# Where VectorE scales a finished head group, and where the second normalisation is written, in a vision tower on eight cores

### What is the reference?

```python
h = tok(x)                                   # state-space kernel: 256 tokens of 256 features per image
h = concat([cls_tok, h])                     # 257 rows
xn = ln_w * norm(norm(h)) + ln_b
q, k, v = heads(xn @ Wq), heads(xn @ Wk), heads(xn @ Wv)     # 16 heads of 64
q, k = rmsnorm(q) * q_gamma * 8, rmsnorm(k) * k_gamma * 8
h = h + merge(softmax(q @ k.T) @ v) @ Wo
z = norm(h)                                  # the second normalisation
s = z @ Win + bin_                           # 256 -> 64
g = sum_i(relu(s * W1[:, i] + b1[:, i]) * W2[:, i]) + b2     # 16 terms, the gates
h = h + g @ Wout + bout
```

### Which lines change?

Six edits. (1) In its slot, VectorE scales a finished group right behind the maxima, ahead of the turned remainder. (2) The second normalisation goes from `h1` into `x` of the image, and TensorE transposes it from there. (3) GpSimd's bias addition from `h1` into `x` comes three slots later in its order, behind a wait for those transposes; the normalisation waits for it no more, and instead GpSimd waits for the normalisation right behind the inverse root; the next image's sum into `h1` waits for the bias addition. (4) Of the last image's output projection, two matmuls move from slot 3 to slot 2 and two from slot 5 to slot 3. (5) The `keep_clock` matmuls ahead of the transposes go from 4 to 2 in the first three images. (6) In the last image they go from 8 to 3.

```diff
 WO_PARTS = [{6: _wo[0:3], 7: _wo[3:8], 8: _wo[8:13], 9: _wo[13:]}] * (BATCHES - 1) + [
-    {1: _wo[0:6] + _wo[9:11], 3: _wo[11:13], 5: _wo[13:15] + _wo[6:9] + _wo[15:]}]
+    {1: _wo[0:6] + _wo[9:11], 2: _wo[11:13], 3: _wo[13:15], 5: _wo[6:9] + _wo[15:]}]
...
-SPARE_XT, SPARE_SCORES, SPARE_Z2, SPARE_LAST = 5, 5, [4] * (BATCHES - 1) + [8], 12
+SPARE_XT, SPARE_SCORES, SPARE_Z2, SPARE_LAST = 5, 5, [2] * (BATCHES - 1) + [3], 12
...
                     half_power(rstd2[:, :], mv2[:, :, 1], s["rstd2_ready"])
+                    wait(pool, s["z2_ready"], b, 1, 1)
+                if slot == NORM2_SLOTS[b.add] + 2:
+
+                    back.wait_ready(pool, b, "z2t")
                     pool.tensor_tensor(x[b.add][:, :, :], h1[:, :, :], wt.b_out[:, :].unsqueeze(1).to_broadcast([P, TT, DIM]),
                                        ALU.add).then_inc(s["hb_ready"], 1)
...
-                            last = tr(bank[:, (c * TT + t) * P:(c * TT + t + 1) * P], h1[:, t, c * P:(c + 1) * P],
+                            last = tr(bank[:, (c * TT + t) * P:(c * TT + t + 1) * P], x[b.add][:, t, c * P:(c + 1) * P],
                                       ident[:, :])
...
                 if not last:
                     max_and_bias(b, slot)
+                if slot == AV_LAG - 1 and started:
+                    output_group(b + -1, GROUPS - 1)
+                elif slot % 4 == (AV_LAG - 1) % 4 and slot > AV_LAG and not last:
+                    output_group(b, (slot - AV_LAG - 3) // 4)
                 if slot >= PT_LAG:
                     if not last:
                         copy_probs(b, slot - PT_LAG)
...
                 if slot == AV_LAG - 1 and started:
-                    output_group(b + -1, GROUPS - 1)
-
                     tt(pcls[:, :, :], ecls[:, :, :], rinv[:, :, :], ALU.mult).then_inc(s["pcls_ready"], 1)
-                elif slot % 4 == (AV_LAG - 1) % 4 and slot > AV_LAG and not last:
-                    output_group(b, (slot - AV_LAG - 3) // 4)
...
                     back.wait_ready(dve, b, "wo")
+                    if b.add:
+                        wait(dve, s["hb_ready"], b + -1, 1, 1)
                     bs.did(tt(h1[:, 0, :], output_bank(b, 0), x[b.add][:, 0, :], ALU.add))
...
                     wait(dve, s["rstd2_ready"], b, 1, 1)
-                    wait(dve, s["hb_ready"], b, 1, 1)
                     for t in range(TT):
-                        bs.did(ts(h1[:, t, :], h1[:, t, :], mv2[:, t, 0:1], rstd2[:, t:t + 1], ALU.subtract, ALU.mult))
+                        bs.did(ts(x[b.add][:, t, :], h1[:, t, :], mv2[:, t, 0:1], rstd2[:, t:t + 1], ALU.subtract, ALU.mult))
```

### Where does the old version spend its time?

One profiled execution on the slowest core, in us unless ns is written; L12 is line 12 of the kernel. 1 busy time (PEld: TensorE's weight loads), 2 busy tenths in 40 slices (PEclk: granted clock), 3 DMA queues, 4 the chain that ended last, 5 costly groups with the idle time before them and its releaser, 6 DMA issues.

```text
span 371.1 us, 8701 instructions; the slowest of 8 cores (368.0 to 371.2 us)
## 1 busy us (share of the span) xinstructions
PE 304.6 (82%) x3200; PEld 225.5 (61%) x3200; DVE 292.2 (79%) x868; ACT 238.3 (64%) x618; POOL 129.1 (35%) x114
## 2 busy tenths in 40 slices
PE   2695368798986899789889878988998999969875
PEld 1695353364663676567667556757766778846532
DVE  5799996653979878987796899799679997775366
ACT  5796362242976868857456897774698984585114
POOL 6599970353190430830343073034305301000020
PEclk9999999987999999999999999999999999989978
DMA  7991022630000000000000000000000000000000
GB/s 194 325 307 58 2 74 73 55 32 1 2 0 2 4 0 2 2 0 4 2 0 2 3 3 0 2 3 28 2 3 1 2 2 4 30 0 2 0 28 30
DMA packets 9105, 11.86 MB, mean 32 GB/s; under 512 B 4820, under 2 KB 7128, under 8 KB 8936
## 3 DMA queue, kind: packets, MB, share of 16 engines
q1 hardware_dynamic: 8920, 11.28, 11.4%
q10 hardware_dynamic: 144, 0.03, 0.0%
HBM read 9.21 MB, written 2.10 MB: 30 GB/s over the span
## 4 chain that ended last, share of the span: by engine, by line
PE 41%; DVE 23%; ACT 8%; issue 7%; POOL 2%; DVEq 0%; ACTq 0%; POOLq 0%
PE bank L1474 8%; PE bank L1545 5%; DVE i_scaled L1752 4%; PE bank L1420 4%; PE bank L1435 4%; PE bank L1497 4%; DVE i_pt L1767 3%; PE bank L1406 3%; PE bank L1488 3%; DVE i_g L1980 2%; DVE i_ss L1905 2%; ACT i_e L1620 2%; ACT turning L1715 1%; ACT i_pt L1636 1%; PE bank L1391 1%
## 5 line engine op out<-in xcount | busy, mean ns | idle before, releaser
L1620 ACT ACTIVATE i_e<-bank,i_nb,i_rq 128x256 f32<-128x256 f32 x128 | 71.4, 569 | 3.1 <-DVE i_scaled L1752 2.9
L1752 DVE TENSOR_SCALAR_CACHE_REDUCE i_scaled<-bank,i_nrq,i_nru 128x256 f32<-128x256 f32 x128 | 64.2, 538 | 0.8 <-PE bank L1406 0.8
L1636 ACT ACTIVATE i_pt<-bank 128x512 f16<-128x512 f32 x64 | 38.7, 604 | 28.2 <-PE bank L1420 28.2
L1767 DVE TENSOR_TENSOR i_pt<-bank,i_pt 128x512 f16<-128x512 f32 x64 | 44.0, 688 | 13.4 <-ACT i_pt L1636 13.0
L1474 PE MATMUL bank<-k_w,i_xnt 128*128 128x512 f16 x192 | 47.8, 387 | 6.5 <-DVE i_xnt L1842 5.2
L1435 PE MATMUL bank<-i_v,i_pt 128*128 128x64 f16 x768 | 33.6, 194 | 21.2 <-DVE i_pt L1767 15.3
L1358 POOL TENSOR_TENSOR i_rk<-i_ss,k_half 128x16 f32<-128x16 f32 x8 | 23.2, 2906 | 77.6 <-DVE i_ss L1910 77.6
L1435 PEld LDWEIGHTS bank<-i_v,i_pt 128*128 128x128 f16 x768 | 27.4, 99 | 35.3 <-DVE i_pt L1767 28.6
L1420 PE MATMUL bank<-k_consts,i_e 128*128 128x128 f32 x256 | 41.0, 283 | 0.0
L1358 POOL TENSOR_TENSOR i_rq<-i_ss,k_half 128x16 f32<-128x16 f32 x8 | 23.3, 2918 | 36.6 <-DVE i_ss L1854 36.6
L1474 PEld LDWEIGHTS bank<-k_w,i_xnt 128*128 128x128 f16 x192 | 18.4, 101 | 25.4 <-ACT i_ce L1684 4.9
(11 more groups left out here) (277 smaller groups left out, 660.6 us busy)
## 6 DMA issues: line engine op xcount, KB each, us to landing
k_w<-wkv SPq DMA_DIRECT2D x2, 1024.0 KB, 13.8
d_w_t<-wqk_t SPq DMA_DIRECT2D x1, 2048.0 KB, 21.2
k_w<-wq SPq DMA_DIRECT2D x1, 1024.0 KB, 9.6
k_wo<-wo SPq DMA_DIRECT2D x1, 1024.0 KB, 24.3
tokens<-turning SPq DMA_DIRECT2D x4, 256.0 KB, 2.3
out<-x_all SPq DMA_DIRECT2D x4, 256.0 KB, 2.1
x_all<-tokens SPq DMA_DIRECT2D x16, 48.0 KB
t_ct<-x SPq DMA_DIRECT2D x1, 512.0 KB, 6.8
```

Source lines behind the costliest of these rows:

```text
L1620: run(e[h % EXP_BUFS][:, t, :], score_bank(b, h)[:, t * SEQ:(t + 1) * SEQ], ACT.Exp, scale=rq[b.parity][:, t, h:h + 1], bias=nb[:, t, h:h ...
L1636: run(pt[h % 2][:, 0, :, :].rearrange("p k q -> p (k q)"), psum[TURN_BANK][:, :], ACT.Copy).then_inc(s["phi_ready"], 1)
L1752: ts(scaled[t][:, :], score_bank(b, h)[:, t * SEQ:(t + 1) * SEQ], nrq[:, t, h:h + 1], nru[:, t, h:h + 1], ALU.mult, ALU.min, accum_out=nb[ ...
L1767: tt(lo, psum[TURN_BANK][:, :], hi, ALU.subtract).then_inc(s["pt_copied"], 1)
```

### What were the times without the change?

| what | before |
|---|---|
| median of 3 runs (lowest to highest) | 373.29 us (373.16 to 373.35) |
| the profiled execution, time | 373.18 us |
| the profiled execution, span of the slowest core | 371.2 us |
| PE busy | 304.6 us, 82% |
| DVE busy | 292.2 us, 79% |
| ACT busy | 238.3 us, 64% |
| POOL busy | 129.1 us, 35% |
| chain that ended last, by engine | PE 41%, DVE 23%, ACT 8%, issue 7%, POOL 2% |

### Did it help?

The changed kernel takes 368.56 us (368.21 to 369.0, 4 runs) against 373.32 us (373.16 to 374.41) of the kernel before on the same chip, medians of four runs each: 4.8 us less. Forecast were 367.0 us, in a range from 363.8 to 370.4.

A forecast was written before the change was run, and what follows sets the result against it. TensorE is busiest (82%) but waits around the turned remainder; the tail is one chain through TensorE, VectorE and GpSimd. Terms 3.0 + 0.3 + 2.1 + 1.15 + 1.0 = 7.5 us, taken as 6.3: 367.0 us, range 363.8 to 370.4.

The forecast's parts named there:

- Images 0 and 1, normalisation released, dummy matmuls halved: Second normalisation, images 0 and 1: result about 1.8 us earlier, TensorE gains about 1.5 us, twice, 3.0 us.
- 0.3 for image 2: Image 2: a gain of one half microsecond at most, entered in the sum as 0.3 us.
- nobody would wait for GpSimd's later work: Images 0 and 1: GpSimd's key scaling ends about 0.5 us later, and no engine was expected to wait for it.
- The tail, transposes 2.1 us earlier by release and eight dummies made three: Last image: normalisation starts 1.46 us earlier, dummies shrink from 3.37 to 1.26 us, transposes come 2.1 us earlier.
- Half of the projection behind the last remainder: Tail: half of eight projection matmuls (2.32 us) moves ahead, filling TensorE's wait for the last remainder; 1.15 us.
- Group scaling ahead of the remainder: TensorE's 5.6 us of waits for scaled groups partly hidden, remainder up to 0.68 us later; counted 1.0 us.
- as the prediction feared: Strongest way to slower: later remainder holds TensorE 0.68 us in twelve groups, 8.2 us, about 378 us; slower 0.04.
- The flat 1.2 us: Taken off the 7.5 us sum, giving 6.3 us, for images' gain lost where VectorE or ScalarE becomes the limit.

### Why was the prediction right on the whole, and where its terms were off?

The kernel became 4.8 us faster (373.32 to 368.56 us); forecast were 6.3 us, out of terms that sum to 7.5. **The main cause is the release of the second normalisation**: VectorE no longer waits for GpSimd's bias addition, and GpSimd's key scaling no longer runs beside it. With this part alone put back, and all others kept, the kernel took 0.9960 of the time before (0.9934 to 0.9986) instead of 0.9867 (0.9845 to 0.9889), so about 3.5 us of the gain were gone, give or take 1.3 us. The same is seen in stretches of the trace: 1.66 us over the attention of images 1 to 3, and 1.7 us from there to the end. In the attention the new group order, put back alone, cost nearly as much, 1.42 us; what sets the release apart is the stretch to the end, where the order costs nothing, and the whole time.

- *Images 0 and 1, normalisation released, dummy matmuls halved: 3.0 us expected, and 0.3 for image 2.* The mechanism was right: the pair of operations fell from 2.09 us to 0.69 us and TensorE's transposes came without a wait. The two slots that hold the pair became 1.95 and 1.35 us shorter, 3.3 us in all. With only GpSimd's key scaling set beside it again, the pair took 1.41 us and 0.90 us of attention time were lost. The size was off, as part was lost again elsewhere: of the 2.84 us by which the attention of images 1 to 3 became shorter, the release, taken last, is worth 1.66 us. What failed is the statement that nobody would wait for GpSimd's later work: at its new place the bias addition meets a small subtraction of VectorE (0.65 us instead of 0.16), and the slot behind the pair became 0.50 us longer in each of the two images. In image 3 a gate term beside the key scaling took 0.99 us instead of 0.35 and VectorE's remainder of the queries ahead of it came 0.47 us late:

```profile
277.79 0.69 DVE L1872 TENSOR_TENSOR i_qt<-bank,i_qt 128x512 f16<-128x512 f32 x1 [0.47 <-ACT i_qt L1669]
278.40 0.99 DVE L1985 SCALAR_TENSOR_TENSOR i_g<-turning,k_cols,i_g 128x128 f32<-128x128 f32 x1
```

  Five slots there are 0.8 us longer (16.35 to 17.14 us), in every kernel of this study that had the release and in none without it. Why the remainder came late is not settled.
- *The tail, transposes 2.1 us earlier by release and eight dummies made three.* From the sum `h1` to the end of the transposes' copy, the median core went from 6.60 to 4.53 us: 2.07 us. That this meets the 2.1 us is in part luck: the term had TensorE busy with three dummies for 1.26 us, and they took 0.82 us, with a wait of 0.47 us for the normalisation behind them. And 0.46 us were given back right behind, where on seven of eight cores the products ran at the lower clock (1.13 us for eight matmuls instead of 0.66). With eight dummies put back into the changed kernel the end was no later, as they ran at the full clock (1.90 us for eight, not 3.4). So it was the release that paid, and the cut of the last image's dummies was worth nothing. The prediction had taken the 3.37 us of a stretch at the lower clock as the price of the dummies at any time.
- *Half of the projection behind the last remainder, 1.15 us.* The four matmuls that moved ahead cost 0.86 us at full clock (1.99 us for eight became 1.13 for four; the 2.32 us that the term came from was a core at a lower clock), and what remained waited 0.26 us for ScalarE's copy of the last turned group, from which the matmuls moved ahead had hidden it. From group scaling to the sum `h1` 6.17 us became 5.63: 0.54 us. The term missed that next wait. This part was not put back by itself, but with the dummies, the key scaling or the group order put back alone the stretch stayed at 5.63 us on all cores, and with the normalisation put back on six of eight.
- *Group scaling ahead of the remainder, 1.0 us.* With the old order put back alone, the attention of images 1 to 3 took 1.42 us more; the whole time (ratio 0.9894, 0.9855 to 0.9934) is not clear of the changed kernel's. The term was right in kind and about right in size: TensorE's waits for the scaled group (5.6 us in six places) vanished, those for the remainder rose from 15.1 to 20.2 us, as the prediction feared, and the sum fell by 0.5 us. Part of the 1.42 us is something else: in the old order the group waits behind the subtraction that the bias addition stretches to 1.25 us. Without the release, fewer dummies and the new order together brought 1.18 us, of which fewer dummies alone brought 0.44 us on the cores that kept their clock, so the order about 0.7 us.
- *The clock, which is no term of the prediction.* It did not decide the sign, but it costs time. With fewer dummies alone, and the normalisation as late as before, five of eight cores fell to half the clock in image 1's attention and the kernel was no faster (ratio 0.9994). Behind the release no core fell there, and the halved dummies of images 0 to 2 were worth 1.06 us.

What each part costs when it is put back alone (1.66, 1.42 and 1.06 us over the attention of images 1 to 3) is more than the 2.84 us that all bring together, so these are not shares of the gain. Fewer dummies (0.44 and 1.06 us) and the new order (0.7 and 1.42 us) are worth more with the release than without it. The flat 1.2 us that the prediction took off its sum covered a part of the losses without naming where they arose.

The stretches add up to the measured 4.8 us only roughly: 2.84 us over the three images' attention on every core, and from there to the end about 2.0 us on undisturbed cores (34.9 to 32.9 us) but 1.1 us on the median core (34.91 to 33.81), since five of eight cores after the change ran at a lower clock ahead of the last scaled group. Whether the change causes that is not shown; with one part or another put back, one to three cores did it.

### What carries over to other kernels?

When one engine's result waits for another engine's work on the same buffer, give the result a place of its own and put that work behind the readers; then look for what the moved work now runs beside. Price dummy matmuls by the clock that they will see, and cut them only after what TensorE waits for comes earlier: cut first, they uncovered a longer wait here, and five of eight cores lost the clock behind it. For changes of some tenths of a microsecond, compare the same marks on all cores, since a reading of only a few slots misled here, and put parts back one at a time without adding up what they cost.

### What did the runs show of the hardware?

- A GpSimd operation stretches a small one of VectorE out of all proportion to its size: 8 columns a row took 1.25 us instead of 0.16 us beside a GpSimd operation of 1.27 us, a pair of 0.69 us took 1.41 and 2.09 us beside key scaling, each of its two operations for image 0 ending 0.15 us behind one of GpSimd's. The remainder and the maxima, which read PSUM, kept their 0.69 and 0.54 us beside the same operations. The Trainium skill, SBUF — State Buffer, section "Who interferes with whom", calls this an exclusive lock of a shared port pair, held for a whole instruction, which VectorE needs for some faster modes, and for two SBUF inputs beside a GpSimd instruction that reads SBUF. The traces agree, as the subtraction ended with GpSimd's operation.
- The same program saw the clock at 1.2 GHz on some of the eight cores and at 2.4 GHz on others, at the same place. With fewer dummies as the only change TensorE waited 1.36 us (0.93 before) for the first image's normalisation; behind that five cores fell and three did not, and the attention of images 1 to 3 took 187.1 to 187.3 us on the five and 185.6 on the three. The wait alone does not decide: behind the same 1.36 us none fell in the next image's attention, and none with the new group order and the moved projection added.
- In the last image three dummies were followed by the lower clock on seven of eight cores and eight by the full clock on all (1.13 against 0.66 us for the same eight products), which made the two counts equal in time: 14.18 and 14.10 us from the sum `h1` to the last addition.
